# A transformer block with a routed, gated state update, one core: the update gate in one wide PSUM tile, high parts of both halves ahead of the full ones, and the next batch's values moved beside the routing's scores

## The chip, the core and the metric

The kernel runs on one core of a Trainium2 chip. A core has a matrix engine (TensorE, PE in the profile, whose weight loads are PEld), a vector engine (DVE), an activation engine (ScalarE, ACT), a general engine (GpSimd, POOL) and a queue engine (SyncE, SP) that here only starts DMAs. Each engine runs its own instructions in program order and waits on semaphores that the others raise. SBUF is the memory on the chip, PSUM the one that TensorE writes. The metric is the device time of one execution, in microseconds (us).

## The reference

16 sequences of 512 tokens with 256 features, and 64 context tokens with 192 features each, all float32. The two layers, cut to their sums:

```python
x = x + self_attn(ln(x, g1, b1))            # 16 heads of 16 features, causal
x = x + cross_attn(ln(x, g2, b2), ctx)      # keys and values from the 64 context tokens
h = ln(x, g3, b3)
x = x + gelu(h @ Wff1 + bff1) @ Wff2 + bff2 # 1024 hidden features
tok = ctx @ W_proj + b_proj
attn = softmax(einsum('bnd,bsd->bns', x, tok) / 16)
ps_n = ln(x, g_state, beta_state); in_n = ln(attn @ tok, g_input, beta_input)
c = concat(ps_n, in_n)
u = sigmoid(c @ W_u + b_u); r = sigmoid(c @ W_r + b_r)
cand = tanh(concat(r * ps_n, in_n) @ W_n + b_n)
out = ln((1 - u) * x + u * cand, g_out, beta_out)
```

## The kernel before

One batch (512 tokens) is one unit of work. Its way is cut into five stages, and the main loop runs one stage of each of five batches in the same pass: N (the first norm), P (queries, keys, values and the row maxima of self-attention), A (the attention itself), B (projection, cross-attention, feed-forward, routing, gated update) and F (the final norm and the store). The loop has 13 passes; three filling phases and fill2 stand ahead of it, three draining phases behind. fill2, the loop and the drains take their steps from one list, ORDER (line 219), a table of step names written out by hand or by a planner: a first letter for the stage, a name, and a number. Every engine walks the list and emits its own part of each step, so the list sets the order on all five at once, POOL and SP included. A step that is moved moves on each engine that has a part in it.

PSUM tiles come from three rings: `bank` (three tiles of one bank), `acc` (one) and `wide` (two tiles of two banks). The tables BANK_OF, ACC_OF and WIDE_OF say which step fills a tile and which semaphore tells that its reader is done. A ring's tiles are handed out in the order of the list, so that a step waits for the reader of whatever stood in its tile before.

Names that the text uses: `Ast.n` and `Apv.n` are the scores of self-attention, turned, and their product with the values; `Ahide.n` is the causal mask between them, on POOL. `Pmax.n` is a score unit for a row maximum, into a wide tile that DVE reduces. `Pv.0` and `Pv.1` are the values (`values`, L1168 on TensorE), read from `hT_a`, the turned first norm. `Bln3T` turns the third norm, `Bff1.n` and `Bff2.n` are the feed-forward. `BxT`, `Broute`, `BrouteT` and `Brouted` are the routing: the state turned, the scores, the exponentials turned, the routed tokens. `BpsnT` and `BinnT` turn the norms of the state and of the routed input. `Bra.f`, `Brb.f` are the reset gate's state and input shares for feature half f, `Bu.f` the update gate, `Bn.f` the candidate, `Pnegm` turns the maxima, `ActxT` and `Ak2` turn the context and make its keys. The steps `..._rstd` are the inverse roots of the norms on POOL (L651, one instruction of four columns), and `Abias_a`, `Bbias_b` and `Bbias_c` add a bias row to the residual there (L662, four instructions).

Matrix products with a large reach are split: each operand is a rounded `hi` part and the rest `lo`, and hi*hi, hi*lo and lo*hi are summed in PSUM. For a gate, `by_high` is four matmuls that read the moving operand's high part and `by_low` two that read its low part. ScalarE makes both the high part and the full one from a PSUM tile, and DVE takes the low part as their difference. Before, `turned_parts` writes high and full of feature half 0, then of half 1, and `turned_high` (the third norm) full, then high, of each half. The update gate's halves lie in two `bank` tiles, and `gate` does state share and input share of a half in one go. `hidden_sb`, the scratch of the exact GELU, lies over `hT_a`, and so does `psnT`, the full state norm. `load_p` loads the next batch's rows into `x_ln` once the first norm is turned.

## Time and profile before

| what | value |
|---|---|
| three runs, median (lowest to highest) | 2227.79 us (2226.22 to 2232.37) |
| the profiled execution, its span | 2232.92 us, 2231.2 us |
| TensorE busy | 2065.0 us, 93% |
| DVE, ScalarE, POOL busy | 68%, 46%, 23% |
| mean granted TensorE clock over the span | 0.965 |
| one pass of the loop | 129.6 us |
| the chain that ended last, by engine | PE 81%, DVE 8%, ACT 6% |

The span is the time from the first to the last instruction that the profile shows; the execution's own time has a little around it. Busy shares are an average over stages with different limits. In the timelines a row is a run of like instructions: its start, its length, engine, line and operation, what it writes and reads (buffer numbers left out), its shape and count, and in brackets how long the engine stood idle before it and what ended that. Where two rows overlap, the start of the next row tells more than the length: matmuls are pipelined.

### The profile page before, as it was taken

Reading aid. Unit: us, or ns where it says so; the run is one execution under the profiler, and the core shown is the slowest. Engines: PE = TensorE matmul, PEld = TensorE weight load, DVE = VectorE, ACT = ScalarE, POOL = GpSimd, SP = SyncE. Lnnn points to the kernel's source line nnn. Section 1 sums busy time; section 2 is a strip of 40 time slices with the busy share of each in tenths; the row PEclk is TensorE's granted clock in tenths of the full one; section 3 lists DMA queues with packets and bytes.
Section 4 is the critical chain, followed back from the end, with each engine's and each line's share of the span. In section 5 each row is a group of like instructions: output and inputs, shape, how many; then the busy total and the mean of one; then the engine's idle time right before and its main releaser. Section 6 shows DMA issues by size and latency. Waiting matters only on the chain.

```text
span 2231.2 us, 34164 instructions
## 1 busy us (share of the span) xinstructions
PE 2065.0 (93%) x13281; PEld 1349.0 (60%) x13281; DVE 1511.0 (68%) x2956; ACT 1034.9 (46%) x1625; POOL 518.1 (23%) x722
## 2 busy tenths in 40 slices
PE   4789999999999999999999999999999999999895
PEld 2344756657575665747566574756657475666664
DVE  4365767767676776768677676767767676765544
ACT  1335454553545455354545535454553545445332
POOL 1122041231314123130412213041221404122211
PEclk8659999999999999999999999999999999999998
DMA  6422112131221213122121312212131211200101
GB/s 178 138 63 83 61 43 75 51 104 40 87 67 42 76 51 105 40 87 67 45 73 51 105 40 90 64 54 70 45 105 40 94 60 52 74 24 10 38 10 38
DMA packets 89808, 147.27 MB, mean 66 GB/s; under 512 B 16176, under 2 KB 38896, under 8 KB 89648
## 3 DMA queue, kind: packets, MB, share of 16 engines
q1 hardware_dynamic: 87344, 136.71, 19.8%
q0 software_dynamic: 2304, 8.39, 1.1%
q8 instruction: 106, 1.74, 0.3%
q14 instruction: 54, 0.44, 0.1%
HBM read 100.49 MB, written 43.52 MB: 65 GB/s over the span
## 4 chain that ended last, share of the span: by engine, by line
PE 81%; DVE 8%; ACT 6%; issue 2%; POOL 1%; SPq 1%; DMA 1%; DVEq 0%; ACTq 0%; POOLq 0%
PE bank L1159 8%; PE acc L1280 7%; PE bank L1332 6%; PE bank L1319 5%; PE wide L1221 5%; PE bank L1147 4%; PE wide L1268 4%; PE bank L1399 3%; PE bank L1347 3%; PE bank L1403 3%; PE wide L1291 3%; PE bank L1242 3%; PE bank L1307 3%; PE bank L1411 3%; PE bank L1351 3%; PE bank L1337 3%
## 5 line engine op out<-in xcount | busy, mean ns | idle before, releaser
L799 ACT ACTIVATE probs<-wide 128x1024 f32<-128x1024 f32 (+2 forms) x384 | 321.1, 882 | 263.7 <-PE wide L1268 215.2
L966 DVE TENSOR_REDUCE negm<-wide 128x2 f32<-128x768 f32 (+3 forms) x352 | 384.3, 1120 | 38.1 <-PE wide L1229 35.0
L651 POOL TENSOR_TENSOR rstd<-ve,neg_half 128x4 f32<-128x4 f32 x96 | 97.4, 1015 | 1127.4 <-DVE ve L923 1127.4
L682 POOL TENSOR_SCALAR_AFFINE_SELECT probs<-probs 128x512 f32<-128x512 f32 x256 | 163.7, 640 | 523.2 <-ACT probs L799 522.8
L1221 PE MATMUL wide<-k_st,q_st 48*128 48x128 f32 (+3 forms) x1024 | 186.6, 409 | 22.2 <-DVE negm L966 11.2
L1280 PE MATMUL acc<-probs,v_sa 128*32 128x512 f32 (+3 forms) x2048 | 187.8, 451 | 3.2 <-POOL probs L682 2.8
L1268 PE MATMUL wide<-q_st,k_st 50*128 50x512 f32 (+3 forms) x1024 | 170.7, 380 | 19.8 <-ACT probs L799 11.4
L1268 PEld LDWEIGHTS wide<-q_st,k_st 50*128 50x128 f32 x1024 | 96.9, 190 | 126.1 <-ACT probs L799 55.0
L948 DVE TENSOR_TENSOR parts<-bank,parts 128x512 fp32r<-128x512 f32 x64 | 43.6, 683 | 174.3 <-ACT parts L750 172.2
L1347 PE MATMUL bank<-wff_hi,gT_hi 128*128 128x256 f32 x512 | 149.3, 292 | 0.0
L1348 PE MATMUL bank<-wff_lo,gT_hi 128*128 128x256 f32 x512 | 143.0, 279 | 0.0
L1351 PE MATMUL bank<-wff_hi,gT_lo 128*128 128x256 f32 x512 | 142.9, 279 | 0.0
L1221 PEld LDWEIGHTS wide<-k_st,q_st 48*128 48x128 f32 x1024 | 93.9, 200 | 78.8 <-issue 38.5
L1159 PE MATMUL bank<-hT_a,wqkv 128*128 128x512 f32 x256 | 122.3, 623 | 2.8 <-ACT hT_a L710 2.8
L818 ACT ACTIVATE hT_a<-bank,bff 128x512 f32<-128x512 f32 x128 | 88.0, 688 | 74.5 <-PE bank L1337 64.6
L1097 DVE TENSOR_TENSOR gT_lo<-hT_a,gT_hi 128x512 fp32r<-128x512 f32 x128 | 88.3, 690 | 50.4 <-ACT gT_hi L820 50.2
L832 ACT ACTIVATE gates<-bank 128x512 f32<-128x512 f32 x32 | 17.4, 594 | 212.5 <-PE bank L1147 212.5
L1229 PE MATMUL wide<-mask_bf,halves_bf 64*128 64x128 bf16 (+3 forms) x1408 | 115.8, 239 | 0.0
L1332 PE MATMUL bank<-h_parts,wff_hi 128*128 128x512 f32 x256 | 109.0, 426 | 1.8 <-ACT h_parts L719 1.8
L973 DVE TENSOR_REDUCE negm<-bank 128x8 f32<-128x512 f32 x128 | 82.5, 686 | 40.7 <-PE bank L1242 40.7
L1403 PE MATMUL bank<-gT_lo,gT_hi 128*128 128x512 f32 x256 | 102.1, 399 | 0.0
L1332 PE MATMUL bank<-h_parts,wff_lo 128*128 128x512 f32 x256 | 101.2, 395 | 0.0
(192 smaller groups left out, 4445.1 us busy)
## 6 DMA issues: line engine op xcount, KB each, us to landing
q_st<-d_q SPq DMA_DIRECT2D x192, 128.0 KB, 3.1
k_st<-d_k SPq DMA_DIRECT2D x192, 128.0 KB, 3.4
gT_hi<-d_w SPq DMA_DIRECT2D x48, 512.0 KB, 4.2
d_q<-parts SPq DMA_DIRECT2D x64, 256.0 KB, 2.4
d_k<-parts SPq DMA_DIRECT2D x64, 256.0 KB, 2.0
x_ln<-in_x_dram SPq DMA_DIRECT2D x16, 512.0 KB, 4.1
xs<-in_x_dram SPq DMA_DIRECT2D x16, 512.0 KB, 4.3
out_dram<-gates POOLq DMA_DIRECT2D x16, 512.0 KB, 3.5
```

Of the source, the lines that this page charges most:

```text
L682: pool.affine_select(out=block, in_=block, compare_op=ALU.is_ge, fill=0.0, base=0, pattern=[[0, HG], [1, P]], channel_multiplier=-1).then_ ...
L799: act.activation(heads.rearrange("p (r i) t -> p r i t", i=2), ps[:, :, 0:len(pairs) * w].rearrange("p i (r t) -> p r i t", t=w), ACT.Exp, ...
L966: dve.tensor_reduce(negm[:, qb, h:h + 2 * per].rearrange("p (m e) -> p e m", e=2), ps[:, :, 0:per * w].rearrange("p a (h w) -> p a h w", w ...
L1159: last = pe.matmul(ps[:, :], w[:, kt, at + f * P:at + f * P + P], rhs[:, kt, :], start=(kt == 0), stop=(kt == NF - 1))
L1221: pe.matmul(ps[:, e, at:at + w], q_st[64 * e:64 * e + SA_K, m, qb * P:qb * P + P], k_st[64 * e:64 * e + SA_K, m, 0:w], start=(i < 2), stop ...
L1268: last = pe.matmul(ps[:, i, at * w:at * w + w], k_st[64 * i:64 * i + SA_KM, m, kb * P:kb * P + P], q_st[64 * i:64 * i + SA_KM, m, kb * P:T ...
L1280: last = pe.matmul(ps[j * QW:j * QW + QW, kb * P:T], v_sa[:, kb, (HG * g + j) * (DH + 1):(HG * g + j) * (DH + 1) + QW], probs[:, st % 2, j ...
L1332: pe.matmul(ps[:, :], w[:, kt, cols_f], h3_hi[:, kt, :], start=first, stop=False)
L1347: pe.matmul(ps[:, 0:D], gT_hi[:, f, tokens], wff2_hi[:, f, :], start=(f == 0), stop=False)
L1348: pe.matmul(ps[:, 0:D], gT_hi[:, f, tokens], wff2_lo[:, f, :], start=False, stop=False)
L1351: last = pe.matmul(ps[:, 0:D], gT_lo[:, f, tokens], wff2_hi[:, f, :], start=False, stop=(f == NFF - 1))
L1403: pe.matmul(ps[:, :], w_lo[k][:, row + kt, f * P:f * P + P], hi[:, kt, :], start=False, stop=False)
```

## The change

Five things change.
1. The update gate's two halves go into one wide tile. Its state share is a step of its own (`Bua`, `Bua.1`), its input share stays `Bu.0` and `Bu.1`; `update_gate` on ScalarE reads the halves when both are full.
2. `turned_parts` serves the third norm too, and writes the high parts of both halves first, then the full ones. The third norm's PSUM tiles are then free when the full part is read, and `h3_low` waits for that.
3. `hidden` (ff1) runs the high matmuls of halves 0 and 1 first, then their low ones.
4. `hidden_sb` lies over `x_ln`, and `load_p` waits for the last GELU.
5. ORDER is another list.

```diff
-        hidden_sb = hT_a
+        hidden_sb = x_ln.rearrange("p (f u) d -> p f (u d)", f=NF)
...
-            "Ast.4 Ahide.3 Bq2.0 Ffinish.0 Apv.3 Ast.5 Ffin_norm Ahide.4 Anorm.0 Ahide.5 Bmax2.0 Apv.4 Ffinish.1 "
...
+            "Ahide.5 Bmax2.1 Ahide.6 Ast.7 Ahide.7 Apv.5 Bmax2.2 Ffinish.2 Apv.6 Bmax2.3 Pprepare Ast.8 Apv.7 "
...
-            "ln3T": [(("ln3T", f), ("h3_hi_done", f + 1)) for f in range(NF)],
+            "ln3T": [(("ln3T", f), ("h3", f + 1)) for f in range(NF)],
...
-            BANK_OF["u", i] = [(("u", i), ("tu_done", i + 1))]
...
+        WIDE_OF["ua", 0] = [(("u", 0), ("tu_done", NF))]
...
                 sp.wait_ge(S["h1"], n("h1", b, 0))
+                if now.phase in ("fill2", "loop"):
+                    sp.wait_ge(S["gelu_lo"], n("gelu_lo", now.batch("B"), NFF))
                 sp.dma_start(x_ln[:, :, :], x_v[b[0] + b[1]]).then_inc(S["x_in"], 16)
...
+            def turned_parts(use, dst, dst_hi, done, hi_done, gain, bias):
+                def step(b, _):
+                    for to, counted in ((dst_hi, hi_done), (dst, done)):
+                        for f in range(NF):
+                            ps = full(act, now, (use, f))
                             act.activation(to[:, f, :], ps[:, :], ACT.Identity, scale=col(gain, f), bias=col(bias, f))\
+                               .then_inc(S[counted], 1)
...
+            def update_gate(b, f):
+                ps = full(act, now, ("u", 0))
+                act.activation(t_u[:, f, :], ps[:, f, :], ACT.Tanh, scale=0.5, bias=half_bias[:, 1, f:f + 1])\
+                   .then_inc(S["tu_done"], 1)
...
+                dve.wait_ge(S["tu_done"], n("tu_done", b, f + 1))
                 dve.scalar_tensor_tensor(out=t_u[:, f, :], in0=t_u[:, f, :], scalar=1.0, in1=cand[:, f, :],
...
+                tiles = {f: free(pe, now, b, ("ff1", f))}
                 for kt in range(NF):
                     if f == 0:
                         pe.wait_ge(S["h3_hi_done"], n("h3_hi_done", b, kt + 1))
                     for w in (wff1_hi, wff1_lo):
+                        pe.matmul(tiles[f][:, :], w[:, kt, f * P:f * P + P], h3_hi[:, kt, :],
+                                  start=(kt == 0 and w is wff1_hi), stop=False)
+                if f == 0:
+                    return
+                if f == 1:
+                    ring, k, _, _ = PLACE[now.phase, ("ff1", 0)]
+                    tiles = {0: TILES[ring][k], 1: tiles[1]}
+                for g, ps in tiles.items():
+                    for kt in range(NF):
+                        if g == 0:
+                            pe.wait_ge(S["h3_lo_done"], n("h3_lo_done", b, kt + 1))
...
+            def update_state(b, f):
+                ring, k, _, _ = PLACE[now.phase, ("u", 0)]
+                ps = (TILES[ring][k] if f else free(pe, now, b, ("u", 0)))[:, f, :]
+                by_high(b, ps, 1, STATE, f, f == 0, True)
+                by_low(b, ps, 1, STATE, f, f == 0, False)
+
+            def update_input(b, f):
+                ring, k, _, _ = PLACE[now.phase, ("u", 0)]
+                ps = TILES[ring][k][:, f, :]
+                by_high(b, ps, 1, INPUT, f, f == 0, False)
+                last = by_low(b, ps, 1, INPUT, f, f == 0, True)
+                if f == NF - 1:
+                    last.then_inc(filled(now, ("u", 0)), 1)
```

On TensorE, behind the turn of the third norm, in a pass of the loop: two score units (`wide<-k_st,q_st` and the mask groups behind each), and what comes next. Before:

```order
L1221 MATMUL wide<-k_st,q_st 128x256 [waits exp_done]
L1221 MATMUL wide<-k_st,q_st 128x256 x3
L1229 MATMUL wide<-mask_bf,halves_bf 128x2x128 x2
L1229 MATMUL wide<-mask_bf,halves_bf 128x2x64 x2
L1221 MATMUL wide<-k_st,q_st 128x384 [waits max_done]
L1221 MATMUL wide<-k_st,q_st 128x384
L1229 MATMUL wide<-mask_bf,halves_bf 128x128 x2
L1229 MATMUL wide<-mask_bf,halves_bf 128x64 x2
L1168 MATMUL bank<-wqkv,hT_a 128x256 [waits v_done]
L1168 MATMUL bank<-wqkv,hT_a 128x256 x3
L1332 MATMUL bank<-h_parts,wff_hi 128x512 [waits h3_hi_done]
L1332 MATMUL bank<-h_parts,wff_lo 128x512
```

Now:

```order
L1226 MATMUL wide<-k_st,q_st 128x256 [waits max_done]
L1226 MATMUL wide<-k_st,q_st 128x256 x3
L1234 MATMUL wide<-mask_bf,halves_bf 128x2x128 x2
L1234 MATMUL wide<-mask_bf,halves_bf 128x2x64 x2
L1226 MATMUL wide<-k_st,q_st 128x384 [waits exp_done]
L1226 MATMUL wide<-k_st,q_st 128x384
L1234 MATMUL wide<-mask_bf,halves_bf 128x128 x2
L1234 MATMUL wide<-mask_bf,halves_bf 128x64 x2
L1337 MATMUL bank<-h_parts,wff_hi 128x512 [waits h3_hi_done,x2_done]
L1337 MATMUL bank<-h_parts,wff_lo 128x512
L1337 MATMUL bank<-h_parts,wff_hi 128x512 [waits h3_hi_done]
L1337 MATMUL bank<-h_parts,wff_lo 128x512
```

The values' second half (`bank<-wqkv,hT_a`) has left this place, as the first half has left the place ahead of the turn; ff1 (`wff_hi`, `wff_lo`) follows the score units directly.

On TensorE, behind the routed tokens: the state share of the reset gate (`w_r_hi`) of half 0, and what comes before half 1. Before:

```order
L1399 MATMUL acc<-gT_lo,w_r_hi 128x512 [waits psn_hi_done,pv_turned]
L1403 MATMUL acc<-gT_lo,gT_hi 128x512 [waits w_lo_in0]
L1399 MATMUL acc<-gT_lo,w_r_hi 128x512 [waits psn_hi_done]
L1403 MATMUL acc<-gT_lo,gT_hi 128x512
L1411 MATMUL acc<-gT_lo,w_r_hi 128x512 [waits psn_lo_done] x2
L1221 MATMUL wide<-k_st,q_st 128x512 [waits max_done]
L1221 MATMUL wide<-k_st,q_st 128x512
L1229 MATMUL wide<-mask_bf,halves_bf 128x128 x2
L1229 MATMUL wide<-mask_bf,halves_bf 128x64 x2
L1399 MATMUL bank<-gT_lo,w_r_hi 128x512 [waits psn_done]
L1403 MATMUL bank<-gT_lo,gT_hi 128x512
L1399 MATMUL bank<-gT_lo,w_r_hi 128x512
```

Now:

```order
L1410 MATMUL acc<-gT_lo,w_r_hi 128x512 [waits psn_hi_done,pv_turned]
L1414 MATMUL acc<-gT_lo,gT_hi 128x512 [waits w_lo_in0]
L1410 MATMUL acc<-gT_lo,w_r_hi 128x512 [waits psn_hi_done]
L1414 MATMUL acc<-gT_lo,gT_hi 128x512
L1422 MATMUL acc<-gT_lo,w_r_hi 128x512 [waits psn_lo_done] x2
L1410 MATMUL wide<-gT_lo,w_u_hi 128x512 [waits psn_hi_done,max_done]
L1414 MATMUL wide<-gT_lo,gT_hi 128x512 [waits w_lo_in1]
L1410 MATMUL wide<-gT_lo,w_u_hi 128x512 [waits psn_hi_done]
L1414 MATMUL wide<-gT_lo,gT_hi 128x512
L1422 MATMUL wide<-gT_lo,w_u_hi 128x512 [waits psn_lo_done] x2
L1410 MATMUL bank<-gT_lo,w_r_hi 128x512 [waits psn_done]
L1414 MATMUL bank<-gT_lo,gT_hi 128x512
```

The score unit between the halves has gone ahead of both, and the update gate's state share of half 0 (`w_u_hi`, into a wide tile) stands in its place.

On POOL, the roots (`rstd`), masks (`probs`) and bias rows (`xs`) from the third norm to the next pass. Before:

```order
L651 TENSOR_TENSOR rstd<-ve,neg_half 128x4
L682 AFFINE_SELECT probs<-probs 128x4x128 x2
L662 TENSOR_TENSOR xs<-xs,bff_row 128x256 x4
L651 TENSOR_TENSOR rstd<-ve,neg_half 128x4 x3
L662 TENSOR_TENSOR xs<-xs,bproj_sa_row 128x256 x4
L682 AFFINE_SELECT probs<-probs 128x4x128 x2
```

Now:

```order
L654 TENSOR_TENSOR rstd<-ve,neg_half 128x4
L685 AFFINE_SELECT probs<-probs 128x4x128
L665 TENSOR_TENSOR xs<-xs,bff_row 128x256 x4
L654 TENSOR_TENSOR rstd<-ve,neg_half 128x4 x2
L665 TENSOR_TENSOR xs<-xs,bproj_sa_row 128x256 x4
L654 TENSOR_TENSOR rstd<-ve,neg_half 128x4
L685 AFFINE_SELECT probs<-probs 128x4x128
```

Of the three roots behind `bff_row` (state norm, input norm, the next batch's first norm) the last now stands behind the addition of `bproj_sa_row`, not ahead of it.

## Rows read from the trace of the kernel before

**Rows 1.** The page, part 1: busy time, share, instructions.
```profile
PE 2065.0 (93%) x13281; PEld 1349.0 (60%) x13281; DVE 1511.0 (68%) x2956; ACT 1034.9 (46%) x1625; POOL 518.1 (23%) x722
```

**Rows 2.** Stretches: length, busy by engine, PEclk, DMA share, GB/s; one pass.
```profile
951.70:1081.30 129.60, 124.36 (x824) 81.46 (x827) 93.63 (x185) 64.11 (x102) 31.54 (x43) 1.00 0.21 67
```

**Rows 3.** TensorE's timeline, gated update: start, length, group, [idle before <-releaser].
```profile
1043.01 1.97 PE L1366 MATMUL bank<-tokT,gates 128*128 128x64 f32 x16 [1.11 <-issue]
...
1046.37 0.68 PE L1229 MATMUL wide<-mask_bf,halves_bf 64*128 64x128 bf16 x4
1046.98 0.44 PE L1375 MATMUL bank<-ident,weighed_sb 128*128 128x128 f32 x2
...
1048.71 2.19 PE L1386 MATMUL bank<-tok,weighed_sb 64*128 64x256 f32 x8
1050.83 0.50 PE L1399 MATMUL acc<-gT_lo,w_r_hi 128*128 128x512 f32 x1
...
1055.43 1.32 PE L1147 MATMUL bank<-ident,xh 128*128 128x128 f32 x8 [0.28 <-DVE xh L934]
1057.51 0.50 PE L1399 MATMUL acc<-gT_lo,w_r_hi 128*128 128x512 f32 x1 [0.76 <-ACT gT_lo L728]
...
1058.85 0.50 PE L1399 MATMUL acc<-gT_lo,w_r_hi 128*128 128x512 f32 x1 [0.62 <-ACT gT_lo L728]
...
1061.75 0.44 PE L1176 MATMUL acc<-ident,ctx_sb 128*128 128x128 f32 x2 [0.32 <-ACT gates L859]
```

**Rows 4.** ScalarE's timeline, the state's turn.
```profile
1048.27 0.78 ACT L728 ACTIVATE gT_lo<-bank,cols 128x512 fp32r<-128x512 f32 x1 [0.43 <-PE bank L1147]
1048.94 0.77 ACT L728 ACTIVATE hT_a<-bank,cols 128x512 f32<-128x512 f32 x1
```

**Rows 5.** DVE's timeline: the input norm, and ln1's norm.
```profile
1054.87 1.38 DVE L934 TENSOR_SCALAR xh<-gates,mv,rstd 128x256 f32<-128x256 f32 x4 [1.12 <-POOL rstd L651]
...
1069.38 3.06 DVE L934 TENSOR_SCALAR x_ln<-x_ln,mv,rstd 128x256 f32<-128x256 f32 x4 [1.12 <-POOL rstd L651]
```

**Rows 6.** POOL's timeline: two roots, and the residual's bias.
```profile
1053.83 1.01 POOL L651 TENSOR_TENSOR rstd<-ve,neg_half 128x4 f32<-128x4 f32 x1 [10.21 <-DVE ve L923]
1068.34 1.01 POOL L651 TENSOR_TENSOR rstd<-ve,neg_half 128x4 f32<-128x4 f32 x1 [13.51 <-DVE ve L923]
1069.32 2.98 POOL L662 TENSOR_TENSOR xs<-xs,bproj_sa_row 128x256 f32<-128x256 f32 x4
```

**Rows 7.** TensorE's timeline, third norm.
```profile
1004.92 1.99 PE L1168 MATMUL bank<-wqkv,hT_a 128*128 128x256 f32 x8
1006.75 1.04 PE L1147 MATMUL bank<-ident,xh 128*128 128x128 f32 x8
1007.72 0.51 PE L1221 MATMUL wide<-k_st,q_st 48*128 48x256 f32 x4
...
1008.67 1.99 PE L1168 MATMUL bank<-wqkv,hT_a 128*128 128x256 f32 x8
1010.31 0.58 PE L1332 MATMUL bank<-h_parts,wff_hi 128*128 128x512 f32 x1
```

**Rows 8.** DVE's timeline, third norm's first low part.
```profile
1009.20 0.94 DVE L1083 TENSOR_TENSOR h_parts<-hT,h_parts 128x512 fp32r<-128x512 f32 x1
```

**Rows 9.** TensorE's timeline, ff1 and score units.
```profile
1013.68 0.26 PE L1229 MATMUL wide<-mask_bf,halves_bf 64*128 64x128 bf16 x4
1013.78 0.43 PE L1221 MATMUL wide<-k_st,q_st 48*128 48x384 f32 x2
1014.04 0.26 PE L1229 MATMUL wide<-mask_bf,halves_bf 64*128 64x128 bf16 x4
1014.24 0.50 PE L1332 MATMUL bank<-h_parts,wff_hi 128*128 128x512 f32 x1
1014.57 0.40 PE L1332 MATMUL bank<-h_parts,wff_lo 128*128 128x512 f32 x1
1014.81 0.40 PE L1332 MATMUL bank<-h_parts,wff_hi 128*128 128x512 f32 x1
```

More of the change, by code:

```diff
@@ L219, in build @@
         ORDER = steps_of(
[15 rows of a table removed]
[12 rows of a table added]
+            "Pv.1 Btok Pmax.18 BrouteT BpsnT Binn_rstd Pmax.19 Bpsn_low Binn_stat.0 Brouted Pmax.20 Bra.0 Bua "
+            "Bra.1 Binn_norm Pmax.21 Aload_x Binn_low BinnT Psplit Bua.1 Abias_a Nln1_stat.0 Brb.0 Nln1_stat.1 "
+            "Brb.1 ActxT Pnegm Nln1_stat.2 Nln1_rstd Ak2 Nln1_stat.3 Bn.0 Bu.0 Bu.1 Nln1_norm Bn.1 Aready ")
         NORM = steps_of("Nln1_stat.0 Nln1_stat.1 Nln1_stat.2 Nln1_stat.3 Nln1_rstd Nln1_norm")
@@ L712, in turned @@
                 return step
-            def turned_high(b, _):
-                for f in range(NF):
-                    ps = full(act, now, ("ln3T", f))
-                    for dst, done in ((hT, "h3"), (h3_hi, "h3_hi_done")):
-                        act.activation(dst[:, f, :], ps[:, :], ACT.Identity, scale=col("g3", f), bias=col("b3", f))\
-                           .then_inc(S[done], 1)
-            def turned_parts(use, dst, dst_hi, name, gain, bias):
+            def turned_parts(use, dst, dst_hi, done, hi_done, gain, bias):
                 def step(b, _):
-                    for f in range(NF):
-                        ps = full(act, now, (use, f))
-                        for to, done in ((dst_hi, f"{name}_hi_done"), (dst, f"{name}_done")):
+                    for to, counted in ((dst_hi, hi_done), (dst, done)):
+                        for f in range(NF):
+                            ps = full(act, now, (use, f))
                             act.activation(to[:, f, :], ps[:, :], ACT.Identity, scale=col(gain, f), bias=col(bias, f))\
-                               .then_inc(S[done], 1)
+                               .then_inc(S[counted], 1)
                 return step
@@ L878, in _ @@
                 "ln2T": turned("ln2T", hT, "h2", "g2", "b2"),
-                "ln3T": turned_high,
-                "psnT": turned_parts("psnT", psnT, psn_hi, "psn", "g_state", "beta_state"),
-                "innT": turned_parts("innT", hT, inn_hi, "inn", "g_input", "beta_input"),
+                "ln3T": turned_parts("ln3T", hT, h3_hi, "h3", "h3_hi_done", "g3", "b3"),
+                "psnT": turned_parts("psnT", psnT, psn_hi, "psn_done", "psn_hi_done", "g_state", "beta_state"),
+                "innT": turned_parts("innT", hT, inn_hi, "inn_done", "inn_hi_done", "g_input", "beta_input"),
                 "split_gates": gates_high,
@@ L885, in _ @@
                 "ff1": gelu, "xT": state_turned, "route": route_exps, "routeT": route_turned, "routed": routed_norm,
-                "rb": gate(0, "r", t_r, "tr_done"), "u": gate(1, "u", t_u, "tu_done"), "n": candidate,
+                "rb": gate(0, "r", t_r, "tr_done"), "u": update_gate, "n": candidate,
             })
@@ L1324, in hidden @@
             def hidden(b, f):
-                ps = free(pe, now, b, ("ff1", f))
-                first = True
+                tiles = {f: free(pe, now, b, ("ff1", f))}
                 for kt in range(NF):
-                    cols_f = slice(f * P, f * P + P)
                     if f == 0:
@@ L1331, in hidden @@
                     for w in (wff1_hi, wff1_lo):
-                        pe.matmul(ps[:, :], w[:, kt, cols_f], h3_hi[:, kt, :], start=first, stop=False)
-                        first = False
-                for kt in range(NF):
-                    if f == 0:
-                        pe.wait_ge(S["h3_lo_done"], n("h3_lo_done", b, kt + 1))
-                    last = pe.matmul(ps[:, :], wff1_hi[:, kt, cols_f], h3_lo[:, kt, :], start=False,
-                                     stop=(kt == NF - 1))
-                last.then_inc(filled(now, ("ff1", f)), 1)
+                        pe.matmul(tiles[f][:, :], w[:, kt, f * P:f * P + P], h3_hi[:, kt, :],
[9 more added lines that the diff above has]
+                            pe.wait_ge(S["h3_lo_done"], n("h3_lo_done", b, kt + 1))
+                        last = pe.matmul(ps[:, :], wff1_hi[:, kt, g * P:g * P + P], h3_lo[:, kt, :], start=False,
+                                         stop=(kt == NF - 1))
+                    last.then_inc(filled(now, ("ff1", g)), 1)
             def hidden_out(b, t):
@@ L1464, in _ @@
                 "routed": route_tokens, "ra": reset_state, "rb": reset_input,
-                "u": gate("u", 1, (STATE, INPUT)), "n": gate("n", 2, (INPUT, RESET)), "new": new_turn,
+                "ua": update_state, "u": update_input, "n": gate("n", 2, (INPUT, RESET)), "new": new_turn,
             })
```

2 lines of the change are left out of this document (1 added, 1 removed), and 25 rows, old and new, of the table ORDER.

## The prediction

> **What bounds the kernel now.** I read the page's busy shares first: TensorE is busy 2065.0 of 2231.2 us [rows 1], so a change pays only where TensorE stands still or where it is slowed. Then the table by stretches: the passes of the main loop repeat every 129.6 us, with 124.36 us of TensorE busy at a granted clock of 1.00 [rows 2] (one pass stands there). The loop has thirteen, and one filling pass ahead of it has nearly the same steps, which makes 14; two draining passes follow. So 5.2 us of a pass are open idle time, and some more hides inside groups. The timeline of TensorE shows where: nearly all of it lies in the gated update between the second half of the feed-forward and the next pass [rows 3]. The reader is to see there, going down: 1.11 us before the routing's scores; a mask group that lasts to 1046.98 from 1046.37 (0.61 us, against 0.20 for such a group in rows 9), so 0.41 us of waiting for the routing's exponentials; the routed tokens, 2.12 us from 1048.71 to 1050.83, against 1.64 us for eight matmuls of the same width [rows 7], so 0.4 us with a break taken off; the turn of the input norm, 0.28 us before it and 2.08 us long (1055.43 to 1057.51) where such a turn takes 0.97 (1006.75 to 1007.72, rows 7), so 1.39 us; 0.62 us inside the reset gate's input share; 0.32 us ahead of the context's turn. Sum: 4.25 us of a pass.
>
> **The change, part by part.**
>
> *Values beside the routing's scores.* The GELU scratch moves off hT_a into x_ln, so hT_a lives on and v.0 and v.1 can run late. v.0 now stands between the state's turn and the scores: 1.7 us of work where 1.11 us were idle, so that wait goes. v.1 stands between the scores and the exponentials' turn, and the 0.41 us go too. What is late next is not the softmax: its exponentials end about 1.5 us before TensorE asks. The x_ln load is issued on SP behind the three loads of the gates' low weights, and waits for the last GELU; its first reader is a statistic behind the input norm's low part, so the whole routing hides it and I cost it at nothing. If that cover were gone, ln1 would be late by the landing, and the turn of the next pass with it.
>
> *High parts of both halves first.* For the state norm ScalarE writes high, high, full, full in place of high, full, high, full. One activation takes 0.67 us from start to start [rows 4]. The reset gate can start earlier, but the second half of the routed tokens needs the PSUM tile of the state's first half, which is free one activation later: that wait grows from 0.4 to about 1.1 us.
>
> *State share of the update gate first.* Ua.0 (1.4 us) runs before the input norm's turn, Ua.1 (1.4 us) between that turn and the reset gate's input share. By themselves they cover the 1.39 and the 0.62 us. But the bias of the next batch's residual (four POOL additions, 2.98 us) has moved in POOL's order from behind ln1's root to directly behind the input norm's root [rows 6]. DVE's input norm waits for that same root, so both start together. Before, the addition met ln1's norm, and four of DVE's instructions took 3.06 us there; the input norm, alone, took 1.38 us [rows 5]. So the input norm ends 1.7 us later than it needs to, and it is on the path. The Trainium skill, "SBUF — State Buffer", section "Who interferes with whom", says that VectorE and GpSimd share one port pair, that a tensor_scalar in a two-port mode and a GpSimd instruction exclude each other, and that the second blocks until the first is done. This trace agrees, 3.06 against 1.38 us, and by that rule, too, the two would take turns here.
>
> The later norm hides part of the longer routed wait, since TensorE, not the chain, pays for the latter: I take 1.6 us for both together. Behind it: ScalarE's two full parts and DVE's second low part are ready about 3.8 us after the turn, TensorE reaches them after Ua.1 and the four high pairs at 3.5, so 0.35 us; the context's turn still waits for the reset gate's tanh, 0.35. The reset chain (two tanh, then three DVE instructions for each half, 0.7 us each, with a statistic between) lost the 5.6 us of update gate that hid it; now the context's turn, negm, k2 and n's input share stand there, some 4 us. Its last low part comes 5.2 us behind the reset gate and is asked for at 5.1: 0.2 us. Idle after: 1.6 + 0.35 + 0.35 + 0.2 = 2.5 us. One break between score units and the gates' matmuls goes (max.20 moves ahead of both gates): 0.2 us. Gain of this stage: 4.25 - 2.5 + 0.2 = about 2.0 us a pass.
>
> *What the values leave behind.* In the stage of the third norm v.0 took 1.83 us (1004.92 to 1006.75) and v.1 1.64 us (1008.67 to 1010.31), with no idle time around them [rows 7]. They covered the norm and the activations behind it. Now pv.15 must wait for its mask on POOL, which waits for the exponentials of st.15 (before, st.15's work stood ahead of a score unit and of both last weighings): 0.6 us. Then ff1.0 and ff1.1 run their high parts first: the second high half is just in time. Their low parts wait for DVE, where the second one ends some 3.6 us behind the turn (before, DVE took 0.94 us for the first of these, which it began at 1009.20, beside POOL's addition [rows 8]). TensorE has 2.9 us of work till then, less 0.25 of starting costs: 0.4 to 0.5 us idle. Sum: 1.0 us lost. The bounds: nothing lost, if the mask is in time; 3.47 us, the whole cover, if they and DVE run late together. I take 1.0, since both waits follow from durations that stand in the rows.
>
> *ff1 and score units taken in turn.* Between ff1.1 and ff2.0 there were three pairs of score units and one single, now four singles, then one pair: two runs more. A mask group before another unit takes 0.10 us (1013.68 to 1013.78), before ff1 0.20 (1014.04 to 1014.24), and the first matmul of ff1 behind it 0.33, against 0.24 for the next [rows 9]. So 0.2 us a break, 0.4 us for two, and 0.2 us more since max.4 now waits for a reduction that stands behind the late low part on DVE. Sum: 0.6 us lost.
>
> *The attention stage* has small moves: one break fewer at the first projection, q2 with one weighing more as cover, pv2.3 one step earlier ahead of the second projection, st.12 closer to st.11. I take 0.3 us gained, between 1 us lost and 1 us gained.
>
> **Sum.** 2.0 - 1.0 - 0.6 + 0.3 = 0.7 us a pass, 9.8 us over 14. The two draining passes have no scores and no values to fill gaps. There ff1.1's high share (0.94 us) runs in the wait for the low parts, and the new candidate starts before the update gate's input share: some 0.9 us each, 1.8 a pass, 3.6 us. Together 13.4 us. The profiled execution took 2232.92 us (span 2231.2 us and 1.7 us around it), so it would be 2219.5; the median of the three runs is 2227.79, 5.1 lower, so 2214.
>
> **Rivals.**
> 1. *The cover holds better than I say*: POOL's addition and the input norm don't meet in full, and the mask of st.15 comes in time. For it: POOL is busy for a fourth of a pass alone (31.54 of 129.6 us, rows 2). Against: POOL's order leaves nothing between the two. Then 0.7 + 0.9 + 1.0 = 2.6 us a pass, 36.4 + 3.6 = 40 us: 2188.
> 2. *The idle time only moves*: what the update gate's state share fills before the reset gate opens again behind it, in the reset chain. For it: the chain is 5.2 us long and has lost 5.6 us of cover. The stage then gains 1.3 us in place of 2.0 and the pass nothing, only the drains pay: 2224.
> 3. *Slower*: the stage of the third norm loses all of the values' cover, as TensorE waits for the norm's root on POOL and for DVE's low parts behind the attention's normalisation. Price: 3.47 in place of 1.0 us, so 1.8 us lost a pass, 25 us, less 3.6: 2249. It decides from 1.7 us of idle time in that stage on. Against it: rows 7 show no wait, and half of the cover is score work that stays.
>
> **How the numbers follow.** Forecast 0.42, rival 1 0.23, rival 2 0.20, rival 3 0.15. What a measurement of this kernel can tell is about 0.3%, 6.7 us: faster means below 2221.1. The forecast lies 7 us under that with an own range of 2202 to 2226, so a fifth of it counts as the same. Faster: 0.34 + 0.23 + 0.04 (rival 2 with better drains) = 0.61. Same: 0.08 + 0.15 = 0.23; slower 0.16. The range, 2182 to 2238, takes in most of rival 1, all of rival 2, and the nearer part of rival 3.
>
> **What would show it.** In the profile after: no idle time before the routing's scores; the input norm's four instructions at about 3 us beside POOL's addition; the routed tokens longer than 2.12 us; the reset chain's halves of n without a wait over 0.5 us; the wait on ff1's low parts near 0.5 us, and that on st.15's mask near 0.6. A pass of 128.9 us. I am wrong if the pass moves by over 2 us either way, if the input norm stays at 1.4 us, or if n's reset share waits over 1 us.

## The result, and the profile after

The changed kernel takes 2237.86 us (median of 7 runs, 2235.04 to 2244.13) beside 2228.89 us for the kernel before on the same chip: ratio 1.0043, 95% interval 1.003 to 1.0056. It is slower; the forecast was 2214 and faster. The profiled execution of after took 2235.04 us (span 2233.3 us), and was the fastest of its seven.

Busy shares first, the line that answers [rows 1]:

```profile
PE 2078.5 (93%) x13281; PEld 1342.3 (60%) x13281; DVE 1519.9 (68%) x2956; ACT 1034.2 (46%) x1625; POOL 529.4 (24%) x722
```

TensorE has the same instructions and is busy 13.5 us longer, in a span only 2.1 us longer. In the two passes of the tables below its open idle time falls from 5.2 to 4.4 us, and its busy time grows by 1.2 us: what was won in open waits came back inside groups that the record counts as busy.

The next two answers are tables by stretches, as [rows 2], of one undisturbed pass each, cut at the first TensorE instruction of five stages: the state's turn (gated update), the next pass's first turned scores (attention), the second projection (third norm), ff1, and ff2. Before:

```profile
1299.96:1334.21 34.25, 31.04 (x172) 22.51 (x170) 27.00 (x63) 14.29 (x28) 5.97 (x7) 1.00 0.19 64
1334.21:1383.88 49.67, 48.51 (x307) 24.55 (x306) 29.95 (x66) 29.98 (x42) 19.41 (x28) 1.00 0.27 91
1383.88:1399.05 15.17, 14.32 (x116) 9.62 (x115) 13.06 (x27) 7.35 (x12) 6.15 (x9) 1.00 0.31 93
1399.05:1414.37 15.32, 15.32 (x93) 10.83 (x91) 12.87 (x16) 10.13 (x18) 0.00 (x0) 1.00 0.14 35
1414.37:1429.52 15.15, 15.15 (x147) 13.92 (x144) 10.73 (x15) 2.32 (x4) 0.00 (x0) 1.00 0.00 1
```

After:

```profile
1561.26:1596.75 35.49, 34.11 (x188) 25.79 (x186) 26.94 (x62) 14.93 (x31) 6.33 (x7) 1.00 0.23 79
1596.75:1646.52 49.77, 48.77 (x305) 24.17 (x305) 31.13 (x68) 30.78 (x43) 19.78 (x28) 1.00 0.28 83
1646.52:1659.44 12.92, 11.08 (x100) 6.71 (x98) 11.60 (x26) 5.03 (x8) 5.09 (x8) 1.00 0.15 39
1659.44:1676.04 16.60, 16.43 (x95) 10.46 (x91) 13.60 (x17) 11.44 (x19) 1.16 (x2) 1.00 0.29 74
1676.04:1691.18 15.14, 15.14 (x146) 13.92 (x143) 10.96 (x14) 1.91 (x3) 0.00 (x0) 1.00 0.00 1
```

The sixteen matmuls of the values went from the third stage to the first. They are worth 3.42 us in the third norm (e3 and e12 below put them back, into two different orders, and the stage grew by 3.42 both times). So, work for work: gated update 3.42 - 1.24 = 2.18 us gained; attention 0.10 lost; third norm 12.92 - (15.17 - 3.42) = 1.17 lost; ff1 1.28 lost; ff2 the same. Net 0.37 us lost: a pass of 129.92 us against 129.56.

On top of that, seven of the 13 passes between the first and the last full gated update of after are 1.0 to 1.7 us longer (130.9 or 131.6 us). In each of them the granted clock is at its lower level (1.2 GHz) for 3.4 us, at two places: the second projection, and the reset gate's state share. Two of the seven, as stretches of after:

```profile
863.30:866.80 3.50, 3.50 (x10) 2.77 (x9) 2.08 (x6) 0.00 (x0) 0.00 (x0) 0.51 0.00 0
921.40:924.80 3.40, 3.40 (x10) 2.62 (x9) 3.29 (x11) 0.30 (x1) 1.78 (x3) 0.50 0.01 2
```

The kernel before has two such stretches in its 13, of 10.2 us, which make two passes 132.9 us.

TensorE's timeline of after, gated update, against [rows 3] (L1377 is the scores, L1234 the mask groups, L1386 the turned exponentials, L1397 the routed tokens, L1152 the norms' turn, L1422 low parts, L1181 the context's turn):

```profile
1563.95 1.89 PE L1377 MATMUL bank<-tokT,gates 128*128 128x64 f32 x16
...
1568.95 0.68 PE L1234 MATMUL wide<-mask_bf,halves_bf 64*128 64x128 bf16 x4
1569.56 0.44 PE L1386 MATMUL bank<-ident,weighed_sb 128*128 128x128 f32 x2
...
1573.02 0.48 PE L1397 MATMUL bank<-tok,weighed_sb 64*128 64x256 f32 x1 [0.62 <-ACT hT_a L725]
...
1580.54 0.44 PE L1152 MATMUL bank<-ident,xh 128*128 128x128 f32 x2 [0.29 <-DVE xh L938]
...
1584.06 0.91 PE L1422 MATMUL acc<-gT_lo,w_r_hi 128*128 128x512 f32 x2
...
1585.75 0.44 PE L1181 MATMUL acc<-ident,ctx_sb 128*128 128x128 f32 x2 [0.31 <-ACT gates L856]
```

The 1.11 us before the scores are gone; the routed tokens now wait 0.62 us for the state's full part; the candidate's reset share (not shown) has no wait. The mask group ahead of the turned exponentials still takes 0.61 us up to their start, as in [rows 3], although the values' second half now stands ahead of it: the 0.41 us that the prediction read there was no wait for the exponentials. DVE and POOL there, against [rows 5, 6], first DVE, then POOL:

```profile
1577.46 3.03 DVE L938 TENSOR_SCALAR xh<-gates,mv,rstd 128x256 f32<-128x256 f32 x4
```

```profile
1577.39 2.94 POOL L665 TENSOR_TENSOR xs<-xs,bproj_sa_row 128x256 f32<-128x256 f32 x4
```

They start together, and the norm takes 3.03 us, as forecast.

TensorE in the third norm and the start of ff1, against [rows 7] (L1226 score units, L1285 the weighings, L1348 ff1's low parts):

```profile
1653.74 0.50 PE L1226 MATMUL wide<-k_st,q_st 48*128 48x256 f32 x4 [0.21 <-ACT probs L796]
...
1655.51 0.64 PE L1285 MATMUL acc<-probs,v_sa 128*32 128x256 f32 x8
1657.12 0.43 PE L1285 MATMUL acc<-probs,v_sa 128*32 128x128 f32 x8 [0.97 <-POOL probs L685]
...
1661.71 1.32 PE L1348 MATMUL bank<-h_parts,wff_hi 128*128 128x512 f32 x4
1663.20 0.44 PE L1226 MATMUL wide<-k_st,q_st 48*128 48x384 f32 x2 [0.17 <-DVE negm L970]
```

The last weighing (pv.15) waits 0.97 us for its mask; a score unit waits 0.21 us; the four low matmuls take 1.49 us to the next start, where four without a wait take 1.02 (rows of e6_v_split, below). Of these 0.47 us, 0.17 is the wait of that next score unit (max.4) for a reduction. DVE at the same place, against [rows 8]:

```profile
1653.58 2.35 DVE L970 TENSOR_REDUCE negm<-wide 128x8 f32<-128x1024 f32 x2 [0.23 <-PE wide L1234]
1655.85 1.69 DVE L938 TENSOR_SCALAR xh<-xs,mv,rstd 128x256 f32<-128x256 f32 x4
...
1660.65 1.36 DVE L1088 TENSOR_TENSOR h_parts<-hT,h_parts 128x512 fp32r<-128x512 f32 x2 [0.59 <-ACT hT L725]
```

Two reductions now stand ahead of the third norm, and the low parts begin 3.2 us behind the start of the turn, where DVE first idles for the full parts.

### The profile page after: what moved, and what is told of

Its sections match the earlier page's. It is cut to its first block, busy times and chain, and to the rows that moved or that the text cites. A ratio compares the mean times of both kernels' runs of the same rounds, so it can differ in the third digit from the quotient of the medians.

```text
span 2233.3 us, 34209 instructions
## 1 busy us (share of the span) xinstructions
PE 2078.5 (93%) x13281; PEld 1342.3 (60%) x13281; DVE 1519.9 (68%) x2956; ACT 1034.2 (46%) x1625; POOL 529.4 (24%) x722
## 4 chain that ended last, share of the span: by engine, by line
PE 77%; DVE 12%; ACT 7%; issue 2%; POOL 1%; SPq 1%; DMA 1%; DVEq 0%; ACTq 0%; POOLq 0%
PE bank L1164 8%; PE acc L1285 6%; PE bank L1324 5%; PE bank L1337 5%; PE wide L1273 5%; PE wide L1226 4%; PE bank L1152 4%; PE bank L1358 3%; PE wide L1296 3%; PE bank L1247 3%; DVE negm L970 3%; PE bank L1362 3%; PE bank L1359 3%; PE bank L1173 2%; PE bank L1348 2%; PE bank L1312 2%
## 5 line engine op out<-in xcount | busy, mean ns | idle before, releaser
L654 POOL TENSOR_TENSOR rstd<-ve,neg_half 128x4 f32<-128x4 f32 x96 | 102.3, 1065 | 1051.3 <-DVE ve L927 1051.3
L1226 PE MATMUL wide<-k_st,q_st 48*128 48x128 f32 (+3 forms) x1024 | 195.8, 409 | 25.8 <-DVE negm L970 11.8
L1285 PE MATMUL acc<-probs,v_sa 128*32 128x512 f32 (+3 forms) x2048 | 194.6, 453 | 16.7 <-POOL probs L685 16.5
L1226 PEld LDWEIGHTS wide<-k_st,q_st 48*128 48x128 f32 x1024 | 94.8, 197 | 103.9 <-issue 55.0
L1102 DVE TENSOR_TENSOR gT_lo<-x_ln,gT_hi 128x512 fp32r<-128x512 f32 x128 | 88.5, 691 | 51.9 <-ACT gT_hi L817 51.0
L815 ACT ACTIVATE x_ln<-bank,bff 128x512 f32<-128x512 f32 x128 | 88.1, 688 | 76.1 <-PE bank L1348 73.3
L1234 PE MATMUL wide<-mask_bf,halves_bf 64*128 64x128 bf16 (+3 forms) x1408 | 120.1, 238 | 0.0
L1285 PEld LDWEIGHTS acc<-probs,v_sa 128*32 128x32 f32 x2048 | 41.0, 109 | 106.4 <-issue 59.2
```

The source lines that it names most:

```text
L1226: pe.matmul(ps[:, e, at:at + w], q_st[64 * e:64 * e + SA_K, m, qb * P:qb * P + P], k_st[64 * e:64 * e + SA_K, m, 0:w], start=(i < 2), stop ...
L1234: last = pe.matmul(diagonal, halves_bf[rows, s, :], mask_bf[rows, s, 64 * s:P].unsqueeze(1).to_broadcast([64, per, P - 64 * s]), start=Fal ...
L1285: last = pe.matmul(ps[j * QW:j * QW + QW, kb * P:T], v_sa[:, kb, (HG * g + j) * (DH + 1):(HG * g + j) * (DH + 1) + QW], probs[:, st % 2, j ...
```

## The experiments

All are compared with the kernel before, which took 2227.9 to 2228.5 us beside them. "A clean pass" is one with no stretch at the lower clock.

**e1_bias_late.** One step of the changed list goes back to its end.

```diff
-... Bua.1 Abias_a Nln1_stat.0 ... Nln1_norm Bn.1 Aready
+... Bua.1 Nln1_stat.0 ... Nln1_norm Bn.1 Aready Abias_a
```

> The changed kernel with one step moved: the residual's bias on POOL again stands last in the list, behind the root of the next batch's first norm. Theory (the stage of the third norm lost more than the gated update gained; the meeting of POOL and DVE at the input norm is a small part): the input norm takes 1.4 us in place of 3.03, the breaks at its turn (0.29), at the reset gate's low parts (about 0.3) and at the context's turn (0.31) shrink, 0.5 to 0.9 us a pass, 7 to 12 us: 2226 to 2231 where the changed kernel has 2237.9. Rival P (the meeting on the port is the main loss): all of the 1.6 us comes back, 23 us: 2215. Rival C (only the stretches at half clock make the difference): no change, 2235 to 2244.

Measured: 2229.11 us, ratio 1.0003 (0.9993 to 1.0013); a clean pass 129.45, the gated update 35.0 in place of 35.5. The input norm, on DVE:

```profile
1572.28 1.39 DVE L939 TENSOR_SCALAR xh<-gates,mv,rstd 128x256 f32<-128x256 f32 x4
```

The theory's size, not rival P's: the norm ends 1.6 us earlier, but TensorE, with other work ahead of the turn, gets there only 0.5 us earlier. Rival C falls too, since the clean pass itself is 0.47 us shorter, 6.6 us over 14 passes; the profiled run also has three stretches at the lower clock in its 13 passes, not seven. The Trainium skill, "SBUF — State Buffer", section "Who interferes with whom", says that a tensor_scalar on VectorE in a two-port mode and a GpSimd instruction shut each other out of one port pair; 3.03 against 1.39 us agrees.

**e2_mask_early.** Only the order around the third norm.

```diff
-Ast.14 Pstack1 Bln3_stat.1 Apv.12 Ahide.14 Pmax.0 Pmax.1 Apv.13 Bln3_rstd Ast.15 Aprepare.1 Ahide.15 ... Apv.15 Bln3_norm
+Ast.14 Pstack1 Bln3_stat.1 Bln3_rstd Apv.12 Ahide.14 Pmax.0 Apv.13 Ast.15 Aprepare.1 Bln3_norm Pmax.1 Ahide.15 ... Apv.15
```

> The changed kernel with only the order around the third norm changed: the last masked scores (st.15) ahead of the second score unit as in the kernel before, the root ahead of st.14's mask on POOL, and the third norm ahead of the second reduction on DVE; the values stay late. Theory: the last two weighings take 1.0 in place of 1.97 us, and the score unit max.1 no longer waits (0.2): 1.0 to 1.3 us a pass, 14 to 18 us: 2220 to 2224. Rival (the values' cover is gone whatever the order, the wait only moves to the norm's turn or to the low parts of the feed-forward): 0 to 0.4 us a pass, 2232 to 2238.

Measured: 2216.92 us, ratio 0.9946 (0.9934 to 0.9958); the stage 11.95 in place of 12.92 us, a clean pass 129.05. TensorE:

```profile
1646.92 1.10 PE L1286 MATMUL acc<-probs,v_sa 128*32 128x256 f32 x16
1647.95 1.09 PE L1153 MATMUL bank<-ident,xh 128*128 128x128 f32 x8
```

The third norm as a stretch:

```profile
1637.97:1649.92 11.95, 11.08 (x101) 6.71 (x99) 10.85 (x24) 5.05 (x8) 5.03 (x8) 1.00 0.14 40
```

Both weighings run in 1.03 us, and the turn follows with no wait. So 0.97 of the stage's 1.17 us were order, and the rival falls. A clean pass gains 0.87 us, a little under the theory's 1.0 to 1.3; the time fell by 21 us, more than 14 such passes give (12 us), and the profiled run has three stretches at the lower clock in its 13 passes, not seven.

**e3_values_back.** Both halves of the values at the third norm again.

```diff
-Bln3T Bbias_c Pmax.2 Pmax.3 Bff1.0 ... Pv.0 Bpsn_norm Broute Pmax.17 Pv.1 Btok
+Pv.0 Bln3T Bbias_c Pmax.2 Pmax.3 Pv.1 Bff1.0 ... Bpsn_norm Broute Pmax.17 Btok
```

> The changed kernel with both halves of the values back at the third norm (first half ahead of the turn, second half behind the two score units). Theory: the stage of the third norm gets back about 1.5 of the 1.9 us it lost, the gated update loses its cover of 1.1 us ahead of the scores and 0.4 us at the exponentials: net 0, 2233 to 2241. Rival V (the move of the values is what costs): the stage gets back 1.9 and the gated update loses under 0.5, 20 us faster: 2218. Rival W (the move of the values pays, the loss is elsewhere): 1 us a pass slower, 2252.

Measured: 2273.66 us, ratio 1.02 (1.018 to 1.0221). The sign is rival W's, the size no theory's. The third norm grows by 3.42 us (16.34 against 12.92), all of the values' work, so in the changed order they cover nothing in that stage; ff1 gets back 0.68 (15.92), the gated update loses 1.33 (33.40). The third norm and ff1 of one pass, and a clean gated update:

```profile
1151.26:1167.60 16.34, 14.50 (x116) 9.71 (x115) 12.67 (x27) 7.34 (x12) 6.25 (x9) 1.00 0.27 72
1167.60:1183.52 15.92, 15.92 (x93) 10.74 (x91) 12.55 (x16) 10.46 (x19) 0.00 (x0) 1.00 0.13 33
802.07:835.47 33.40, 30.90 (x173) 22.77 (x171) 26.84 (x62) 13.62 (x27) 6.33 (x7) 1.00 0.25 84
```

That is a clean pass of 130.6 us, 9 us a run. The rest goes with the clock: behind the idle 1.11 us ahead of the scores it falls for 6.8 to 13.7 us in nine of the 14 gated updates. One gated update of this kernel, 35.81 us long, as a stretch:

```profile
1065.67:1101.48 35.81, 33.93 (x172) 24.75 (x170) 26.78 (x62) 13.64 (x27) 6.33 (x7) 0.90 0.24 79
```

**e4_paired.** Score units in pairs.

```diff
-Pmax.4 Bff1.2 Pmax.5 Bff1.3 Pmax.6 Bff1.4 Pmax.7 Bff1.5 Bpsn_rstd Pmax.8 Bff1.6 Bgates_lows Bff1.7 Pmax.9 Pmax.10
+Pmax.4 Pmax.5 Bff1.2 Bff1.3 Pmax.6 Pmax.7 Bff1.4 Bff1.5 Bpsn_rstd Pmax.8 Pmax.9 Bff1.6 Bgates_lows Bff1.7 Pmax.10
```

> The changed kernel with the score units between the feed-forward's tiles in pairs again, as in the kernel before (max.4 and max.5 ahead of ff1.2, and so on). Theory: two breaks of 0.2 us fewer, max.4 waits as before: 0.4 to 0.6 us a pass, 6 to 8 us: 2230 to 2232. Rival (the GELU's chain on ScalarE and DVE sets this stretch, or breaks are free): no change, 2236 to 2240.

Measured: 2239.5 us, ratio 1.0042 (1.0025 to 1.0059): no gain. ff1 takes 16.49 in place of 16.60: max.4 and max.5 now wait 0.16 and 0.32 us for reductions that stand behind the late low parts on DVE, which eats the two breaks.

**e5_bias_mask.** The edits of e1 and e2 together.

> Both repairs in one kernel: the residual's bias last on POOL (as in e1_bias_late) and the third norm's order (as in e2_mask_early). Theory (the two sit in different stages, so they add): a pass without half-clock stretches 129.92 - 0.5 - 0.9 = 128.5 us, 2237.9 - 8.8 - 21 = 2208. Rival (one chain, the second repair finds the first one's time already spent): 2216, as e2_mask_early alone.

Measured: a clean pass of 128.47 us, as the theory said; but 2219.99 us (2208.32 to 2230.43 over 12 runs), ratio 0.9959 (0.9938 to 0.9981). Each run states its mean granted clock; (1 - clock) x 2 x span is its time at the lower level (in steps of 4 us, as the clock has three digits). Over the 12 runs that is 128 to 178 us and follows the time almost without scatter (correlation 0.99, 0.44 us for each us at the lower level). The fastest run, at 128 us, took 2208.32. So the two repairs add up pass by pass, and the median lost part of it again with the clock.

**e6_v_split.** On e5: the values' first half at the third norm, the second ahead of the scores.

```diff
-Pmax.3 Bff1.0 ... BxT Bpsn_stat.3 Pv.0 Bpsn_norm Broute Pmax.17 Pv.1 Btok
+Pmax.3 Pv.0 Bff1.0 ... BxT Bpsn_stat.3 Pv.1 Bpsn_norm Broute Pmax.17 Btok
```

> The kernel with both repairs, and of the values the first half back at the third norm, behind the two score units and ahead of the feed-forward; the second half stands ahead of the routing's scores. Theory: the low parts of the feed-forward no longer wait (0.67 us, as in e3_values_back), the routing's exponentials are no longer covered (0.4 us back): 0.2 to 0.3 us a pass, 3 to 4 us under the kernel with both repairs. Rival (a wait in the gated update brings the clock down more often, as e3_values_back showed): 10 us or more above it.

Measured: 2206.59 us, ratio 0.99 (0.9875 to 0.9925), 13 us under e5 in place of 3 to 4. ff1's low parts no longer wait (15.92), and the gated update is shorter by the whole half (33.29 against 35.01). The theory's 0.4 us for the exponentials did not come back because there was none: the group that was read as that wait takes 0.6 us in before, in after, in e3 and here alike. One half ahead of the scores covers the 1.11 us. The low parts without a wait:

```profile
1641.96 1.09 PE L1348 MATMUL bank<-h_parts,wff_hi 128*128 128x512 f32 x4
1642.98 0.44 PE L1226 MATMUL wide<-k_st,q_st 48*128 48x384 f32 x2
```

**e7_old_list.** The changed code under the old list.

```diff
-Nload_p Ast.0 Bproj.0 ... Pmax.15 Bpsn_stat.1 ... Bu.0 Bu.1
+Ast.0 Bproj.0 ... Nload_p Pmax.15 Bpsn_stat.1 ... Bua Bua.1 Bu.0 Bu.1
```

> The new code under the old list: the steps in the order of the kernel before, the state share of the update gate directly ahead of its input share, the load of the next rows where the changed kernel has it. So only the wide tile, the high parts first and the feed-forward's high halves first are left of the change. Theory (the code alone neither covers nor opens much; the list made both the gain and the loss): a pass of 129.3 to 130.0 us, 2224 to 2235. Rival (the high parts first are what costs, since the low parts of the third norm come later): 0.7 to 1.2 us a pass more, 2238 to 2246.

Measured: 2270.14 us, ratio 1.0191 (1.017 to 1.0212): above both. Its cause is neither theory's. The gated update is 33.68 (0.57 gained by code alone), the third norm 15.17, ff1 15.68 (0.36 lost), but the attention stage takes 53.15 us in place of 49.67. TensorE at its start, the first projection:

```profile
1622.68 2.99 PE L1324 MATMUL bank<-wproj_sa,attT 128*128 128x256 f32 x8 [1.78 <-DVE k_diag L960]
```

The update gate has left the `bank` ring, which starts at its first tile in every pass, so the steps behind it get other tiles, and the context's keys, last in the old list, land in the tile that the next pass's first projection takes while DVE still reads it. 1.78 us of wait, and in it or behind it 3.4 us at the lower clock, in all 13 passes. The changed list has the keys earlier. The run says nothing on the theories beyond its stages.

**e8_late_values.** The kernel before with the scratch moved and the values late; with the scratch goes the load of the next rows, which waits for the last GELU and stands behind it, as in the change (left out of the diff here).

```diff
-hidden_sb = hT_a
+hidden_sb = x_ln.rearrange("p (f u) d -> p f (u d)", f=NF)
-Pv.0 Bln3T Pmax.2 Pmax.3 Pv.1 Bff1.0 ... BxT Broute Pmax.17 Btok
+Bln3T Pmax.2 Pmax.3 Bff1.0 ... BxT Pv.0 Broute Pmax.17 Pv.1 Btok
```

> The kernel before with one thing of the change alone: the GELU's scratch off hT_a, and the values late (first half ahead of the routing's scores, second half behind the score unit max.17); all else as before. Theory (from e3_values_back: their leaving costs the third norm nearly nothing and the feed-forward's low parts 0.7 us, and gives 1.4 us in the gated update): 0.7 us a pass, 10 us: 2218. Rival (as predicted at first: the third norm and ff1 lose 1.0 us by it): 0.4 us a pass, 2223. Rival S (the stage loses all the cover, 2 us or more): 2236 or more.

Measured: 2256.71 us, ratio 1.0131 (1.0113 to 1.0149): rival S. The gated update gains 1.35 us; the third norm loses 1.64 and ff1 0.97. The three as stretches, in this order:

```profile
1434.96:1471.28 36.32, 34.20 (x188) 25.52 (x186) 27.13 (x63) 15.64 (x32) 5.99 (x7) 1.00 0.18 63
1520.95:1534.35 13.40, 11.26 (x101) 6.62 (x99) 11.64 (x26) 5.69 (x9) 5.14 (x8) 1.00 0.40 96
1534.35:1550.63 16.28, 15.69 (x90) 10.52 (x90) 14.27 (x18) 10.48 (x17) 1.04 (x2) 1.00 0.19 55
```

TensorE there (L1149 the turn, L1334 ff1's high parts):

```profile
1531.51 1.32 PE L1149 MATMUL bank<-ident,xh 128*128 128x128 f32 x8 [0.70 <-DVE xh L936]
...
1534.35 0.47 PE L1334 MATMUL bank<-h_parts,wff_hi 128*128 128x512 f32 x1 [0.58 <-ACT h_parts L721]
...
1535.60 0.50 PE L1334 MATMUL bank<-h_parts,wff_hi 128*128 128x512 f32 x1 [0.55 <-ACT h_parts L721]
```

Three waits that the values had hidden: the norm behind a reduction on DVE, and each high part behind the full one on ScalarE. In the old order and code they covered 2.6 us of 3.42.

**e9_max20.** On e5: one score unit moved into the routed tokens' wait.

```diff
-Pmax.19 Bpsn_low Binn_stat.0 Brouted Pmax.20 Bra.0
+Pmax.19 Bpsn_low Binn_stat.0 Pmax.20 Brouted Bra.0
```

> The kernel with both repairs (e5_bias_mask), and the score unit max.20 moved from behind the routed tokens to ahead of them, so that it stands in their wait of 0.63 us for the state's full part. Theory: that wait shrinks to 0.1, a pass without half-clock stretches takes 128.0 in place of 128.47 us, and the half-clock stretches that began 1.5 us behind that wait are gone: 8 to 12 us under e5_bias_mask, 2208 to 2212. Rival (the state's turn on ScalarE sets when the second half of the routed tokens starts, so the same time is waited at the turn of the input norm): a pass of 128.4 us, 2217 to 2222.

Measured: 2202.96 us (2199.59 to 2203.41), ratio 0.9882 (0.9867 to 0.9898). TensorE:

```profile
1546.13 0.48 PE L1227 MATMUL wide<-k_st,q_st 48*128 48x512 f32 x2
...
1547.86 1.13 PE L1398 MATMUL bank<-tok,weighed_sb 64*128 64x256 f32 x4 [0.20 <-ACT hT_a L726]
```

The wait is 0.20 in place of 0.62 us, a clean pass 128.05 (0.42 less, 6 us a run), and the profiled run has stretches at the lower clock only at the start, in one drain and at the end. Nor do the runs spread: 123 to 128 us at the lower level, against 155 us in e5's median. So the other 11 us under e5 go with the clock. That covering the routed wait is what kept the clock up is not shown: e2_mask_early and e6_v_split keep that wait of 0.62 us, none of their 14 gated updates has a stretch behind it, and e2's runs spend as little time at the lower level (124 to 133 us).

**e10_all** and **e11_old_third.** e10 is e6 with the pairs of e4 and max.20 as in e9. e11 is e10 with the old code of the third norm: `turned_high`, and `hidden` with each half's low matmuls directly behind its high ones (the diff shows one line of it).

```diff
-"ln3T": turned_parts("ln3T", hT, h3_hi, "h3", "h3_hi_done", "g3", "b3"),
+"ln3T": turned_high,
```

> The best parts in one: both repairs, the values split (e6_v_split), max.20 ahead of the routed tokens, and the score units of the feed-forward in pairs. Theory: with the low parts in time the pairs save their two breaks, 0.4 us, and the routed wait 0.5 us: a pass of 126.8 us against 127.65 in e6_v_split, 11 us: 2195. Rival (pairs bring back the wait of max.4 and max.5, as in e4_paired, and the routed wait moves on): 2204 to 2210.

> As e10_all, with the third norm's turn and the feed-forward's first layer in the old code: full and high part of one half, then of the other, and each half of ff1 with its low part directly behind. Theory (the high parts first make DVE's first low part 0.7 us later, which only costs): the feed-forward stage at 15.3 us, 0.2 to 0.6 us a pass under e10_all, 2187 to 2192. Rival (the old order lets ff1 wait for its second high part without the values' second half ahead of it): 0.3 us a pass more, 2199.

Measured: e10 2195.2 us, ratio 0.986 (0.9832 to 0.9887), a clean pass 127.07; e11 2194.5, ratio 0.9845 (0.9828 to 0.9861), a clean pass 126.7:

```profile
1407.64:1534.30 126.66, 124.10 (x823) 81.32 (x822) 93.25 (x184) 64.25 (x101) 33.14 (x43) 1.00 0.22 69
```

In e10 the pairs gain 0.24 us of ff1 (15.68), now that the low parts are in time; the old code gains 0.38 more (15.30). e7 agrees: there the new code cost ff1 0.36 us. The medians of e10 and e11 can't be told apart; the passes can.

**e12_repaired_back.** e2 with both halves of the values back at the third norm.

> As e2_mask_early (the third norm's order repaired, the bias early), with both halves of the values back at the third norm, the first ahead of the turn and the second behind the score units. It tells what the move of the values is worth when the third norm's order is good. Theory: the gated update loses 1.4 us, the feed-forward gets 0.67 back: 129.6 to 129.8 us a pass without half-clock stretches against 129.0, and with as few stretches as e2_mask_early 2225 to 2228. Rival (the idle time ahead of the routing's scores brings the clock down in most passes, as in e3_values_back): 2245 to 2265.

Measured: 2241.06 us (2228.56 to 2265.59), ratio 1.0052 (1.003 to 1.0074), a clean pass 129.6, as the theory had it; the median lies between the theory and the rival, and the runs spend 143 to 235 us at the lower level. In a good order the move of the values is worth 0.55 us a clean pass (129.05 in e2), and over 20 us by the medians, most of which goes with the clock (e2: 124 to 133 us).

## Why the prediction was wrong

**The gated update: right, with some luck in the size.** 2.0 us a pass were forecast, 2.18 came. Every sign stood where the text put it: no idle time ahead of the scores, 0.62 us in the routed tokens, the norm at 3.03 us beside POOL, 0.31 us ahead of the context's turn, no wait in the candidate. But two errors cancelled in large part. The 0.41 us at the exponentials were no wait, so less could be won; and the waits left came to some 1.5 us (0.62, 0.29 ahead of the norm's turn, 0.28 in the reset gate's low parts, 0.31) in place of 2.5. Nor does nearly all of a pass's open idle time lie in this stage, as the text has it: of 5.2 us it has 3.2, the attention 1.2 and the third norm 0.85 (the first table). Of the gain, 1.35 are the values (e8), 0.85 the rest (e3: 34.25 - 33.40).

**"What the values leave behind": the step that failed, in size.** 1.0 us was forecast. The third norm lost 1.17 us, and the start of ff1 0.68 (what e3 gives back): 1.85. The two waits that it named are there, the mask at 0.97 us and not 0.6, the low parts at 0.30, with 0.17 behind them that the text had put under ff1 (max.4). It missed the 0.21 us of a score unit for its tile, and 0.21 us in ff1's high matmuls (the eight take 2.27 us, in e6 2.06), ahead of which the trace names no wait. And the cover was not what was lost at the mask and the score unit: the values cover nothing in that stage when they are put back, neither in the changed order (e3) nor in the mended one (e12), and the order alone gives 0.97 us back (e2). The text did name the order, st.15 behind the score unit, but priced it too low.

The loss passes the 1.7 us from which the third rival decides. Its outcome came, slower, but by other waits than the two it named first: not the root on POOL, and of the low parts 0.30 us. TensorE waiting for the norm and for the turned parts is real in the old order (e8: 2.6 us lost); that the new list and the high parts first removed part of it is likely, but no run took them apart. The first rival falls with the norm at 3.03 us and the late mask, the second with the candidate, which has no wait.

**ff1 and score units: right in size, partly for another reason.** 0.6 us was forecast, 1.28 - 0.68 = 0.60 came. Breaks are only 0.24 of it (e10); 0.38 is the new code of the third norm (e11; 0.36 in e7), which the text counted as no cost; and undoing the breaks alone gains nothing, since a wait takes their place (e4).

**The attention: wrong.** 0.3 us was forecast as a gain, 0.10 was lost. Its open idle time fell by 0.16 us and its busy time grew by 0.26; no run took its moves one by one, so the cause stays open. So a clean pass came to -0.37 in place of +0.7 us: over 14 passes 5 us lost, not 10 gained. Of the 1.07 us between the two, 0.85 are the values' term and 0.40 the attention, and the gated update gave 0.18 more than forecast.

**What was left out: the clock.** The sum took each stage at the clock of rows 2 and had no term for a change of it. By the mean clocks after spends 152 us at the lower level (median of 7 runs), before 138 (the 17 runs beside e1). A straight line through the runs of before gives 0.26 to 0.29 us of time for each us there, through those of after 0.42, so those 14 us are 4 to 6 us, near half of the 9 us between the medians. Every stretch in the passes of after begins behind a wait of 0.62 to 0.66 us, but that these waits decide is not shown: the wait of 0.66 us ahead of the second projection stands in every pass of before and of e9 too, and the clock falls behind it in none.

**The drains** can't be judged: from the last full pass on the profiled runs take 283.2 us before and 279.6 after, 3.6 us less, as forecast. But before spends 36.5 us of that at the lower clock and after 27.1, and at the slopes above those 9.4 us are 2 to 4 us by themselves.

Parts of the change are sound. With the third norm's order mended, the bias late, the values split, one score unit moved, the score units in pairs and the old third-norm code, it is 1.55% faster than before (e11).

## What to carry to other kernels

When work is moved to cover a wait, list for the place it leaves what each engine does in the order that will stand there, not in the old one: here order cost 1 us that cover could not have saved. Compare passes by stage and count moved work on both sides; then a whole kernel's 0.4% falls apart into +2.2 and -2.5. Where TensorE is near full, look in the trace at what the clock does behind each wait before two medians are compared, and fill waits of half a microsecond with any unit of ready work.
